# Attention with two heads packed as 64-row tiles and three rotating PSUM banks

### What does this kernel compute?

```python
def _L0_attn_ref(x, W_qkv, b_qkv):
    NUM_HEADS = 16
    B, D, N = x.shape
    H = NUM_HEADS
    p = N // H
    qkv = (x @ W_qkv + b_qkv).reshape(B, D, 3, H, p).transpose(2, 0, 3, 1, 4)
    q, k, v = (qkv[0], qkv[1], qkv[2])
    scores = jax.nn.softmax(jnp.einsum('bhip,bhjp->bhij', q, k), axis=-1)
    out = jnp.einsum('bhij,bhjp->bhip', scores, v)
    return out.reshape(B, D, N)
...
xn = _layernorm(x, axis=-1)
x = x + _L0_attn_ref(xn, ...) + _L0_ffn_ref(xn, ...)
xn = _layernorm(x, axis=-1)
x = x + _L1_attn_ref(xn, ...) + _L1_ffn_ref(xn, ...)
```

### Which lines change?

Two heads h and h + 8 now share one slot of the stacks: one lies in rows 0 to 63, the other in rows 64 to 127, each with its 48 data rows, three maximum rows and zeros. A score matmul and a score tile for the maxima therefore contract over 64 and 48 rows, and consecutive ones use the two row halves in turn and write different banks. The stacks take half as much SBUF, and their loads are twice as many DMAs of half the size. Three PSUM banks rotate through a fixed list of uses (score tiles, turned maxima, turned outputs), and each use waits for the end of the use three places before. TensorE's order within a unit becomes: two score tiles of the next batch, two scores, two score tiles, two scores, then the products. The queries of a score tile are now 128 consecutive tokens and no longer every fourth, so ScalarE copies the turned maxima without reordering them.

The core of the diff (left out: the formulas of the bank waits, the twin changes in the first maxima, and the index changes in the value products and in the normalisation):

```diff
-SR = 96
+ROWS = 64
+SR = 48
 MR = SR + 3
 HH = H // 2
+HQ = HH // 2
...
+def max_place(n):
+
+    j, e, t = n // (2 * T), n % 2, n % (2 * T) // 2
+    return j, e, t, (j // HQ) * HH + e * HQ + j % HQ
...
+    slots = slice(hf * HQ, (hf + 1) * HQ)
+    for e in range(2):
+        cols = slice((e * HH + hf * HQ) * L, (e * HH + (hf + 1) * HQ) * L)
+        for name, rows in (("q", Q_ROWS), ("k", K_ROWS)):
+            src, dst = R[name + "_dram"].rearrange("b c (p h) t -> b c p (h t)", p=HD), R[name + "s"]
+            for lo, hi in ROW_RUNS:
+                c = rows[lo]
+                if rows[hi - 1] == c:
+                    part = src[bass.ds(b, 1), c, :, cols].to_broadcast([hi - lo, HD, HQ * L])
+                else:
+                    part = src[bass.ds(b, 1), c:c + hi - lo, :, cols].rearrange("o c p t -> (o c) p t")
+                sp.dma_start(dst[e * ROWS + HD * lo:e * ROWS + HD * hi, u, slots].rearrange("p h t -> p (h t)"),
+                             part).then_inc(R["stacked"][u][hf], 16)
...
+TURNS = 3
+
+
+def bank_order():
+
+    order = []
+    for w in range(4 * T):
+        order += [("max", 4 * w + n) for n in range(4)]
+        if w == 1:
+            order.append(("nm", 1))
+        if w == 2:
+            order.append(("out", 3))
+        if w % T == 1 and w > T:
+            order.append(("out", w // T - 1))
+        if w == 2 * T + 3:
+            order.append(("nm", 0))
+    return order + [None] * (-len(order) % TURNS)
+
+
+BANK_ORDER = bank_order()
+
+
+def bank(kind, n):
+
+    return BANK_ORDER.index((kind, n)) % TURNS
...
-        p_s = ps("p_s", [P, 2, L])
+        p_r = ps("p_r", [P, TURNS, L])
         p_o = ps("p_o", [P, L])
-        p_m = ps("p_m", [P, L])
-        p_to = p_m[:].rearrange("p (t g c) -> p t g c", t=T, g=4)
-        p_nm = p_m[0:3 * HH, 0:L // 2].bitcast(BF16)
+
+        def p_to(g):
+            return p_r[:, bank("out", g)].rearrange("p (t g c) -> p t g c", t=T, g=4)
+
+        def p_nm(hf, opening=False):
+            return p_r[0:3 * HH, TURNS - 1 if opening else bank("nm", hf), 0:L // 2].bitcast(BF16)
...
-                sp.dma_start(qs[SR:MR, u, h * HH:(h + 1) * HH],
-                             R["nm_dram"][h].rearrange("(c j) t -> c j t", c=3)).then_inc(nm_in[h], 16)
+                for e in range(2):
+                    sp.dma_start(qs[e * ROWS + SR:e * ROWS + MR, u, h * HQ:(h + 1) * HQ],
+                                 R["nm_dram"][h].rearrange("(c e j) t -> e c j t", c=3, e=2)[e]).then_inc(nm_in[h], 16)
...
-                h, t = n // T, n % T
-                pe.wait_ge(max_done, b * SCORES + n - 1)
-                q, k = qs[0:SR, u, h], ks[0:SR, u, h]
-                nc.tensor.matmul(p_s[:, n % 2], q[:, t::T], k, start=True, stop=True).then_inc(s_done, 1)
-
-            def turn_max(b, hf, turned):
-
+                j, e, t, _ = max_place(n)
+                wait_bank(b - 1, "max", n)
+                q, k = (x[e * ROWS:e * ROWS + SR, u, j] for x in (qs, ks))
+                nc.tensor.matmul(p_r[:, bank("max", n)], q[:, t * P:(t + 1) * P], k, start=True, stop=True).then_inc(s_done, 1)
...
-                h = 4 * g + n
-                q, k = qs[:, u, h], ks[:, u, h]
+                q, k = (z[y * ROWS:(y + 1) * ROWS, u, 2 * g + x] for z in (qs, ks))
...
-                    for n in range(4):
-                        scores(b, u, w, n, first)
-                        if more and n > 0:
-                            max_scores(b + 1, 1 - u, 4 * w + n - 1)
+
+                    for x in range(2):
+                        for n in range(2 * x, 2 * x + 2):
+                            if more:
+                                max_scores(b + 1, 1 - u, 4 * w + n)
+                        for n in range(2 * x, 2 * x + 2):
+                            scores(b, u, w, n, first)
                     if w > 0:
                         products(b, u, w - 1, first)
                     elif not first:
                         products(b - 1, 1 - u, UNITS - 1, False)
                     if w == 1:
-                        turn_max(b, 1, None if first else b * 4 - 1)
+                        turn_max(b, 1)
                     if w == 2 and not first:
-                        turn_out(b - 1, 3, True)
+                        turn_out(b - 1, 3)
                     if w % T == 1 and w > T:
-                        turn_out(b, w // T - 1, more)
-                    if more:
-                        max_scores(b + 1, 1 - u, 4 * w + 3)
-                        if w == UNITS // 2 + 3:
-                            turn_max(b + 1, 0, b * 4 + 2)
+                        turn_out(b, w // T - 1)
+                    if w == UNITS // 2 + 3 and more:
+                        turn_max(b + 1, 0)
...
-                nc.scalar.activation(nmT[:].rearrange("m (q t) -> m t q", t=T),
-                                     p_nm.rearrange("m (t q) -> m t q", t=T), ACT.Copy).then_inc(nmT_kept, 1)
+                nc.scalar.activation(nmT[:], p_nm(hf, first and hf == 0), ACT.Copy).then_inc(nmT_kept, 1)
...
-                keep(heads, "qs", [P, 2, H, L], BF16)
-                keep(heads, "ks", [P, 2, H, L], BF16)
+                keep(heads, "qs", [P, 2, HH, L], BF16)
+                keep(heads, "ks", [P, 2, HH, L], BF16)
```

More of the change, by code:

```diff
@@ L64 @@
 ROW_RUNS = [(0, 3), (3, 5), (5, 6)]
-HALF_STACKS = 2 * len(ROW_RUNS) * 16
+HALF_STACKS = 2 * 2 * len(ROW_RUNS) * 16
+def max_place(n):
+    j, e, t = n // (2 * T), n % 2, n % (2 * T) // 2
+    return j, e, t, (j // HQ) * HH + e * HQ + j % HQ
 def load_stacks(sp, R, b, u, hf):
[L72 to L81, removed]
+    slots = slice(hf * HQ, (hf + 1) * HQ)
[11 more added lines that the diff above has]
+                             part).then_inc(R["stacked"][u][hf], 16)
 def norm_and_project(nc, A, R):
@@ L405, in place_max @@
                 sp.wait_ge(nm_out, n * 16)
-                sp.dma_start(qs[SR:MR, u, h * HH:(h + 1) * HH],
-                             R["nm_dram"][h].rearrange("(c j) t -> c j t", c=3)).then_inc(nm_in[h], 16)
+                for e in range(2):
+                    sp.dma_start(qs[e * ROWS + SR:e * ROWS + MR, u, h * HQ:(h + 1) * HQ],
+                                 R["nm_dram"][h].rearrange("(c e j) t -> e c j t", c=3, e=2)[e]).then_inc(nm_in[h], 16)
             sp.wait_ge(ones_set, 1)
             for u in range(2):
-                sp.dma_start(ks[SR:MR, u], ones[:].unsqueeze(1).to_broadcast([3, H, L])).then_inc(ones_in, 16)
+                for e in range(2):
+                    sp.dma_start(ks[e * ROWS + SR:e * ROWS + MR, u], ones[:].unsqueeze(1).to_broadcast([3, HH, L])).then_inc(ones_in, 16)
             for h in range(2):
@@ L490, in _, with taken @@
         def _(pe):
-            def max_scores(b, u, n):
-                h, t = n // T, n % T
-                pe.wait_ge(max_done, b * SCORES + n - 1)
-                q, k = qs[0:SR, u, h], ks[0:SR, u, h]
-                nc.tensor.matmul(p_s[:, n % 2], q[:, t::T], k, start=True, stop=True).then_inc(s_done, 1)
-            def turn_max(b, hf, turned):
+            def taken(b, kind, n):
+                if isinstance(b, int) and (b < 0 or b == 0 and (kind, n) == ("out", 3)):
+                    return None
+                if isinstance(b, int) and b >= B - 1 and (kind == "max" or (kind, n) == ("nm", 0)):
+                    return None
+                if kind == "max":
+                    return max_done, (b + 1) * SCORES + n + 1
+                if kind == "nm":
+                    return nmT_kept, (b + 1 - n) * 2 + n + 1
+                return at_done, b * 4 + (0 if n == 3 else n + 1)
@@ new lines, in wait_bank @@
+            def wait_bank(b, kind, n):
+                at = BANK_ORDER.index((kind, n))
+                for back in range(1, len(BANK_ORDER) // TURNS):
+                    before, p = (b, at - back * TURNS) if at >= back * TURNS else (b - 1, at - back * TURNS + len(BANK_ORDER))
+                    if isinstance(before, int) and before < 0:
+                        if p == len(BANK_ORDER) - 1:
+                            pe.wait_ge(nmT_kept, 1)
+                            return
+                        continue
+                    found = BANK_ORDER[p] and taken(before, *BANK_ORDER[p])
+                    if found:
+                        pe.wait_ge(*found)
+                        return
@@ L501, in turn_max @@
+            def max_scores(b, u, n):
+                j, e, t, _ = max_place(n)
+                wait_bank(b - 1, "max", n)
+                q, k = (x[e * ROWS:e * ROWS + SR, u, j] for x in (qs, ks))
+                nc.tensor.matmul(p_r[:, bank("max", n)], q[:, t * P:(t + 1) * P], k, start=True, stop=True).then_inc(s_done, 1)
+            def turn_max(b, hf, opening=False):
                 pe.wait_ge(parts_done, b * 2 + hf + 1)
[L502 to L505, removed]
+                if not opening:
+                    wait_bank(b - 1 + hf, "nm", hf)
@@ L506, in turn_max @@
                 for t in range(T):
```

(62 more changed lines are left out.)

### What does the profiler show before the change?

One profiled execution on the slowest core, in us unless ns is written; L12 is line 12 of the kernel. 1 busy time (PEld: TensorE's weight loads), 2 busy tenths in 40 slices (PEclk: granted clock), 3 DMA queues, 4 the chain that ended last, 5 costly groups with the idle time before them and its releaser, 6 DMA issues. The chain is left out here.

```text
span 1695.8 us, 22204 instructions
## 1 busy us (share of the span) xinstructions
PE 1280.9 (76%) x5850; PEld 634.3 (37%) x5892; DVE 1218.0 (72%) x2132; ACT 845.9 (50%) x1287; POOL 773.5 (46%) x674
## 2 busy tenths in 40 slices
PE   4669695999899996898077875987467767777775
PEld 2445221222222221898044444962123223332232
DVE  6768674777777760454476762649799999999996
ACT  3433163666566675787021221448665555555553
POOL 4221107752000000000788335017698888888884
PEclk9789797999999998899577887999799999989999
DMA  3540086332112100344222152221000000000001
GB/s 107 172 105 9 4 245 180 87 84 53 35 38 46 39 9 20 110 133 112 78 69 68 61 160 68 76 65 29 11 1 0 1 1 1 1 0 0 0 1 50
DMA packets 131335, 98.70 MB, mean 58 GB/s; under 512 B 26409, under 2 KB 119035, under 8 KB 129659
## 3 DMA queue, kind: packets, MB, share of 16 engines
q1 hardware_dynamic: 123051, 80.85, 17.5%
q0 software_dynamic: 8192, 16.79, 3.5%
HBM read 48.89 MB, written 40.24 MB: 53 GB/s over the span
## 5 line engine op out<-in xcount | busy, mean ns | idle before, releaser
L635 DVE TENSOR_REDUCE nmax_sb<-p_s 128x1 f32<-128x512 f32 x448 | 286.0, 686 | 118.0 <-PE p_s L496 115.4
L1790 POOL TENSOR_TENSOR y_dbu<-y_du,y_bs 128x512 f32<-128x512 f32 x256 | 321.1, 1278 | 60.2 <-ACT y_bs L1870 59.3
L612 ACT ACTIVATE pr<-p_st 128x1024 f32<-128x1024 f32 x256 | 251.4, 1026 | 151.6 <-PE p_st L518 150.1
L1925 DVE TENSOR_TENSOR_SCAN y_h<-y_p_da,y_dbu 128x512 f32<-128x512 f32 x256 | 299.1, 1208 | 18.5 <-POOL y_dbu L1790 16.1
L1823 PE MATMUL y_p_y<-y_hc,ident_sb 128*128 128x512 f32 x512 | 267.4, 640 | 27.8 <-DVE y_yz L1943 16.2
L1885 ACT ACTIVATE y_p_da<-y_dl,A_neg_sb 128x512 f32<-128x512 f32 x256 | 177.0, 692 | 197.4 <-DVE y_h L1925 197.3
L496 PE MATMUL p_s<-ks_sb,qs_sb 96*128 96x512 bf16 x448 | 181.0, 404 | 23.5 <-DVE nmax_sb L635 20.6
L518 PE MATMUL p_st<-qs_sb,ks_sb 128*128 128x512 bf16 x471 | 163.4, 387 | 27.4 <-DMA qs_sb<-max_rows 19.0
L1823 PEld LDWEIGHTS y_p_y<-y_hc,ident_sb 128*128 128x128 f32 x512 | 98.3, 201 | 126.1 <-issue 63.9
L468 POOL TENSOR_TENSOR acc_sb<-acc_sb,att 128x512 f32<-128x512 f32 (+1 forms) x8 | 10.2, 1270 | 280.3 <-DMA att<-heads_out 280.3
L529 PE MATMUL p_o<-pr,va 128*32 128x512 f32 x1024 | 137.6, 609 | 0.4 <-ACT pr L612 0.4
(11 more groups left out here) (282 smaller groups left out, 2158.5 us busy)
## 6 DMA issues: line engine op xcount, KB each, us to landing
a_table<-zeros SPq DMA_DIRECT2D x1, 7168.0 KB, 27.5
axs<-a_table SPq DMA_DIRECT2D x28, 256.0 KB, 3.0
a_answers<-ay SPq DMA_DIRECT2D x28, 256.0 KB, 2.4
bw_sb<-in_L_ffn_gate_up_proj SPq DMA_DIRECT2D x1, 4096.0 KB, 13.7
q_parts<-qk_p SPq DMA_DIRECT2D x8, 384.0 KB, 2.6
k_parts<-qk_p SPq DMA_DIRECT2D x8, 384.0 KB, 3.3
qs_sb<-q_parts SPq DMA_DIRECT2D x16, 192.0 KB
ks_sb<-k_parts SPq DMA_DIRECT2D x16, 192.0 KB
```

Of the source, the lines that this page charges most:

```text
L612: nc.scalar.activation(pr[:, w % 2, 2 * x:2 * x + 2], p_st[:, x], ACT.Exp).then_inc(exp_done, 1)
L635: nc.vector.tensor_reduce(nmax[:, t, h:h + 1], p_s[:, n % 2], AX.X, ALU.max, negate=True).then_inc(max_done, 1)
L1790: nc.gpsimd.tensor_tensor(dbu[:, n % 2, c], du[:, u, c], bs[:, n % 2], ALU.mult).then_inc(dbu_done, 1)
L1925: nc.vector.tensor_tensor_scan(h[:, n % 4, c], p_da[:, c], dbu[:, n % 2, c], 0.0, ALU.mult, ALU.add).then_inc(h_done, 1)
```

### How fast was the old version?

| what | before |
|---|---|
| time, median of 3 runs | 1700.23 us (1699.5 to 1706.39) |
| the profiled execution: its time, its span in the trace | 1697.52 us, 1695.8 us |
| TensorE matmul busy, share of the span | 1280.9 us, 76% |
| TensorE weight load busy | 634.3 us, 37% |
| VectorE busy | 1218.0 us, 72% |
| ScalarE busy | 845.9 us, 50% |
| GpSimd busy | 773.5 us, 46% |
| granted TensorE clock, mean of the core | 0.909 of full speed |
| exponentials of attention (line 612), count and mean | 256, 1026 ns |
| granted clock from 340 to 440 us, and from 620 to 660 us | 1.00, 1.00 |

### What was expected?

The prediction took attention to be bound by VectorE's row maxima and TensorE, nearly level and waiting for each other. Of 79 us of loop waits, 30 us would stay: 49 us gained, giving 1651 us, range 1628 to 1685 us.

### Did it help?

Faster: a run takes 3.0% less time than it did.

| what | before | after |
|---|---|---|
| time, median | 1699.87 us (4 runs, 1698.47 to 1706.39) | 1649.19 us (4 runs, 1647.12 to 1652.89) |
| ratio after to before, 95% interval | | 0.9699 (0.9683 to 0.9716) |
| span of the profiled execution | 1695.8 us | 1648.2 us |
| busy TensorE, VectorE, ScalarE | 1280.9, 1218.0, 845.9 us | 1215.3, 1207.6, 845.1 us |
| granted TensorE clock, mean | 0.909 | 0.897 |

A forecast was written before the change was run, and what follows sets the result against it.

The forecast's parts named there:

- The limit: In attention's batches 1 to 6, 79 us of VectorE's idle time in the running loop, 13 us a batch, comes from TensorE.
- What stays idle: Of VectorE's 79 us, 5 us a batch, 30 us in all, stays for turned outputs and doubled stack DMAs.
- The change acts on both causes: Parallel row halves cut a unit's eight matmuls from 1.8 to about 0.9 to 1.2 us; the third bank covers the products.
- The third bank covers the products, and VectorE's maxima then set the loop: In attention's loop, three maxima give VectorE 1.9 us of work against 1.07 us of products; its maxima then bound the loop.
- Turned outputs: In attention they now take a bank; 5 us a batch was left for them and the doubled number of stack DMAs.
- Batch 0 gains nothing: Batch 1 starts when its maxima come through the DMA queue (19.0 us wait); a faster batch 0 only lengthens that wait.
- The strongest way to the other side: Row halves run serially, leading score tiles block; each of 96 units grows 0.15 us: 1715 us; slower by over 0.5%: chance 0.07.
- Batch 7: Attention's last batch has no maxima and was to stay as it was.

### Why was the prediction right, and where it was not?

The forecast was 1651 us, with 1628 to 1685 us as the range; 1649.19 us was measured.

**The main cause.** The kernel gains because VectorE, which takes the row maxima, waits less for score tiles in batches 1 to 6: 79.3 us of idle time in the running loop became 34.0 us. The third bank does the decisive part. With packed heads and TensorE's order as before, the kernel took 1703.25 us with two banks for the score tiles and 1641.64 us with three. With one head per slot at full height and the same order, three banks took 1671.25 us against 1700.08 us of the kernel before. So the packing is worth 30 us once the third bank is there (1671.25 to 1641.64 us) and gained nothing without it, and the bank is worth some 29 us without the packing and 62 us with it. The 29 us include the changed order of the tokens in a score tile, which no run took out by itself. That the packing's part comes from two row halves running at once, and not from smaller tiles, is shown by placing neighbouring matmuls of the changed kernel in the same half: 1677.81 us.

**The limit: right. What stays idle: nearly the right sum, from other parts.** The forecast said that 79 us of VectorE's idle time in batches 1 to 6 come from TensorE, and that 30 us of it would stay, all for the turned outputs and the doubled number of stack DMAs. 34.0 us stayed, of which only 14.7 us stand in front of the turned outputs; 19.3 us are waits for score tiles and VectorE's own pauses, which the forecast put at nothing. Not counted either was that the maxima themselves take less time, 245.1 to 238.0 us for 384 of them (four in a row 2.48 us instead of 2.54 us). Together, from TensorE's start in batch 1 to the start of the last of these 384 maxima it was 342.9 us before and is 292.8 us now: 50.1 us, where 49 us were forecast. That the two agree to 1 us is partly luck, since one miss made up for the other.

**"The change acts on both causes": right in the sum, incomplete as a mechanism.** The forecast added a faster TensorE and a third bank as if each removed its own piece. Packed heads with two tile banks (1703.25 us) gain nothing: the third tile waits for a maximum, and from there to VectorE's next maximum lie 1.74 us, with no pair of halves in them, while VectorE has two maxima of 0.62 us. The plain unit of that kernel is 0.10 us shorter than before, which longer units at the turns between batches and stretches at the lower clock take back. Only when tiles wait in three banks does TensorE's serial time become the limit that packing can cut: a unit at full height with three banks is 2.84 us of matmuls without a wait. The Trainium skill, in "TensorEngine Tiling (Array Packing)", section "PSUM Bottleneck", says that tiling speeds up TensorE but not the emptying of PSUM; the 1703.25 us with packed heads and two tile banks agree.

**"The third bank covers the products, and VectorE's maxima then set the loop": wrong by a little.** The forecast set three maxima (1.9 us) against the products alone (1.07 us). In the new order TensorE's way from a unit's last tile to the next unit's first one also holds a pair of scores, the step to the products and the tile itself: from 343.62 to 345.54 us, 1.92 us, against 1.86 us of maxima at 0.62 us. VectorE still stops for 0.22 us in a plain unit, which takes 2.71 us and not 2.48 us. With the order of before kept, the last tile of a unit comes right behind the products, the unit is 2.49 us, and the kernel took 1641.64 us. The forecast named the tiles at the head of TensorE's new order only in its opposite case, together with halves that don't overlap; where the halves do overlap, the new order costs 7.6 us.

**Turned outputs: too dear in the forecast, and not a new cost.** Of the 5 us a batch left for them and for the extra DMAs, VectorE's wait in front of the turned outputs takes 14.7 us in six batches, 2.5 us a batch. A unit with a turned output took 0.99 us more than a plain one before (4.17 against 3.18 us) and takes 0.84 to 1.0 us more now (3.55 to 3.71 against 2.71 us), so sharing the rotating banks has not made the turns dearer. The doubled number of stack loads shows no wait of its own in the loop.

**Batch 0 gains nothing: nearly right.** Batch 1 starts at 280.5 us instead of 282.0 us, and the wait for its maxima in the DMA queue grew from 19.0 to 23.3 us. Batch 7, forecast to stay, went from 39.2 to 37.4 us between the last maximum and the last normalisation.

**The strongest way to the other side** was that the halves would run one after the other, at 1715 us. They overlap. And with neighbouring matmuls placed in one half the kernel was still 22.6 us faster than the one before (1677.81 us); the third bank remains there.

**Not settled.** Attention's last normalisation starts 53.4 us earlier in the profiled execution (664.1 to 610.7 us), and the experts of layer one start 52.7 us earlier, but the state-space scan of layer two only 48.7 us earlier and the last store 47.5 us earlier. Those stages aren't touched. The profiled execution of the kernel before was itself 2.4 us below its median, which may be part of it; no run looked for the rest.

### What carries over to other kernels?

When two engines hand tiles to each other, write down the stretch in which the producer does something else, from its last tile to its next one and with everything in it, and compare it with the consumer's time for the tiles that fit in the banks; if the tiles don't cover it, a faster producer gains little. Add the buffer first and then speed up the producer: here neither step shows its full worth without the other (some 29 us for the buffer without the faster producer, nothing for the faster producer without the buffer, 59 us for both in the same order). And time an accompanying reorder by itself, in the kernel that it will stand in: here it cost 7.6 us with packed heads and three banks and made no clear difference at full height (1672.45 against 1671.25 us). When you read waits, remember that a row names only the last thing waited for: a cost that appears in a new row, as the turned outputs did, may be an old one.

### What did the runs show of the hardware?

- Two bf16 matmuls of 512 columns on different 64-row halves, writing different banks, last 0.38 to 0.39 us together, as one does alone; on the same half, two last 0.59 us.
- In the kernel with neighbours in one half, a half did not wait for matmuls of the other half that stand before its own in program order: the first four matmuls of a plain unit lie on one half, and the fifth, on the other half, starts 0.04 us after the first (in 57 units of the trace), while the second to the fourth start 0.23, 0.44 and 0.66 us after it.
- Shorter contraction alone brought no speed: two matmuls last 0.59 to 0.61 us over 48 or 64 rows of one half, and 0.60 to 0.61 us over 96 or 128 rows.
- VectorE pauses for 2.3 to 2.6 us with no releaser in the profile about where its batch loop begins (2.61 us in the kernel before at 455.7 us, 2.36 us in the kernel with packed heads, two tile banks and the order of before). With two banks TensorE stops with it (2.68 and 2.45 us); in the latter kernel the granted clock fell to its lower level (0.50) after such a pause and stayed there for about 10 us, with the eight products at 1.93 us instead of 1.06 us. With packed heads, three banks and the order of before, the same pause (2.34 us at 424.1 us) stopped TensorE for 1.21 us, and the clock stayed at 1.00. The pause is not the only thing ahead of a dip: the other four of the two-bank kernel follow stops of TensorE of 0.75 to 1.01 us, while a stop of 1.00 us at 403.2 us has no dip behind it. In the changed kernel the clock was 1.00 in every 20 us window from 300 to 600 us.
